# Last attention layer and experts of a decoder: receptances, a quad's addition and the first experts in another order

## What was changed

It moves work within the programs of four engines and adds or removes no computation. On ACT, quad 0's receptance moves from the middle of the attention of quad 2 to its end, and quad 3's moves from the place behind the gelu of expert 5 to the place behind that of expert 9; quad 3's output is evicted behind the gelu of expert 1 instead of expert 0. On DVE, the addition of the down product of quad 3 with its statistics goes ahead of the four scans of quad 2, and half of its normal tiles behind the first of them; POOL makes the other half ahead of its first `aug` addition. POOL adds quad 0's receptance behind its `aug` additions. On PE, the first product of expert 1 and the second product of expert 0 go ahead of the output product of quad 3. The maximum of quad 0's router scores goes ahead of `apply`, and the last statistics move into the experts of quad 1.

```diff
--- before.py
+++ after.py
@@ -2878,13 +2878,13 @@
             pe.wait_ge(G.loaded["l3_moe"], 16)
             rate(0)
             first(0, 0)
-            for j in range(QUAD):
-                project(LAST, j)
+            first(0, 1)
             for q in range(NQ):
                 for e in range(E):
                     second(q, e)
                     if (q, e) == (0, 0):
-                        first(0, 1)
+                        for j in range(QUAD):
+                            project(LAST, j)
                     if e + 2 < E:
                         first(q, e + 2)
                     elif q < LAST:
@@ -2949,7 +2949,7 @@
                     nc.scalar.activation(aug[:, c, :], q_sb[:, c, :], ACT.Sigmoid, scale=w["aug"][:, c:c + 1]).then_inc(aug_set, 1)
                 act.wait_ge(s_made, q + 1)
                 nc.scalar.copy(s_row[:], G.ps[0:H, S_BANK, :]).then_inc(s_copied, 1)
-                if q > 1:
+                if q == LAST:
                     receptance(q - 2)
                 act.wait_ge(shifted, q + 1)
                 nc.scalar.activation(probs[:], probs[:], ACT.Exp, scale=DH ** -0.5).then_inc(exped, 1)
@@ -2971,6 +2971,8 @@
                         silu(q + 2, c - 1)
                 if q + 2 < NQ:
                     silu(q + 2, 3)
+                if q == LAST - 1:
+                    receptance(0)
 
             def take_tokens(q):
                 act.wait_ge(m_turned, q + 1)
@@ -3023,12 +3025,14 @@
                 for e in range(E):
                     gelu(q, e)
                     if (q, e) == (0, 0):
+                        exponentials(0)
+                    if (q, e) == (0, 1):
                         take_out(LAST)
-                        exponentials(0)
                     if e == 5:
                         take_gates(q)
                     if (q, e) == (0, 5):
                         receptance(LAST - 1)
+                    if (q, e) == (0, 9):
                         receptance(LAST)
                     if e == 10 and q < LAST:
                         take_tokens(q + 1)
@@ -3269,14 +3273,18 @@
                     round_x(f + 1)
                 if q == LAST:
                     stats(q - 1)
+                if f == LAST:
+                    add_down(f)
                 scan(q, 0)
+                if f == LAST:
+                    normals(f)
                 scan(q, 1)
-                if f < NQ:
+                if f < LAST:
                     add_down(f)
                 if f + 1 < NQ:
                     times_gate(f + 1, 0)
                 scan(q, 2)
-                if f < NQ:
+                if f < LAST:
                     normals(f)
                 if f + 1 < NQ:
                     times_gate(f + 1, 1)
@@ -3284,9 +3292,10 @@
                 if f + 1 < NQ:
                     times_gate(f + 1, 2)
                     times_gate(f + 1, 3)
+                if q == LAST:
+                    below_max(0)
                 if q > 0:
                     apply(q - 1)
-            below_max(0)
             for q in range(NQ):
                 best_two(q)
                 for e in range(E):
@@ -3303,7 +3312,7 @@
                         attended_spreads(LAST)
                     if (q, e) == (0, 9):
                         received_spreads(LAST - 1)
-                    if (q, e) == (0, 10):
+                    if (q, e) == (1, 1):
                         received_spreads(LAST)
                     if e == 1 and q > 0:
                         close(q - 1)
@@ -3390,18 +3399,22 @@
                     shifts(q - 2)
                 if q == LAST:
                     received_normals(0)
-                if q > 1:
+                if q == LAST:
                     receive(q - 2)
                 if q > 0:
                     out_scale(q - 1)
                 if f + 1 < NQ:
                     scale_x_up(f + 1)
+                if f == LAST:
+                    attended_normals(f)
                 add_aug(q, 0)
                 add_aug(q, 1)
-                if f < NQ:
+                if f < LAST:
                     attended_normals(f)
                 add_aug(q, 2)
                 add_aug(q, 3)
+                if f == LAST:
+                    receive(0)
                 if q > 0:
                     add_out(q - 1)
             received_normals(LAST - 2)
```

## What the kernel has to compute

```python
x = x + _L2_ffn_ref(_layernorm(x), ...)           # fp4 rounding, gate/up, down
x = x + _L3_attn_ref(_layernorm(x), ...)          # linear attention: a scan over tokens
x = x + _L3_xattn_ref(_layernorm(x), ctx, ctx, w, u)
x = x + _L3_ffn_ref(_layernorm(x), ...)           # 14 experts, two best per token

def _L3_attn_ref(x, Wq, bq, Wk, bk, Wv, bv, Wo, bo, alpha, aug_param, ln_scale, ln_bias):
    q, k, v = ...                                  # 8 heads of 64
    decay = sigmoid(alpha)
    def step(state, qkv):
        attn = softmax(einsum('bhd,bhd->bh', q_t, k_t) * scale, axis=-1)
        new_state = decay * state + (1.0 - decay) * attn[..., None] * v_t
        return (new_state, new_state)
    states = lax.scan(step, init, (q, k, v))
    aug = sigmoid(q * aug_param)
    out = (q * states + aug).reshape(b, s, h * d) @ Wo + bo
    return layernorm(out) * ln_scale + ln_bias

def _L3_xattn_ref(r, k, v, w, u):
    wkv = ...                                      # needs only ctx, made earlier
    return sigmoid(r) * wkv                        # sigmoid(r): the receptance

def _L3_ffn_ref(h, gate_w, w1, b1, w2, b2):
    probs = softmax(x @ gate_w.T); top2_p, top2_i = top_k(probs, 2)
    hh = gelu(einsum('nd,edf->nef', x, w1) + b1)   # every expert for every token
    all_out = einsum('nef,efd->ned', hh, w2) + b2
    ...                                            # weighted sum of the two best
    return clip(x + moe_out, -100.0, 100.0)
```

## The kernel as it stood

| what | value |
|---|---|
| median of 3 runs | 1717.16 us (1716.86 to 1717.72) |
| the profiled execution: its time, its span | 1709.27 us, 1707.2 us |
| busy PE / DVE / ACT / POOL over the span | 87% / 68% / 53% / 42% |
| PE busy, mean granted clock, 1490 to 1515 us | 20.34 us of 25, 0.94 |
| PE busy, mean granted clock, 1515 to 1540 us | 20.87 us of 25, 0.85 |
| PE busy, mean granted clock, 1540 to 1565 us | 25.00 us of 25, 1.00 |
| PE's longest wait for ACT (L2857 for L2992), 1400 to 1545 us | 8.8 us, once |

### One profiled run, no edit

One profiled execution on the slowest core, in us unless ns is written; L12 is line 12 of the kernel. 1 busy time (PEld: TensorE's weight loads), 2 busy tenths in 40 slices (PEclk: granted clock), 3 DMA queues, 4 the chain that ended last, 5 costly groups with the idle time before them and its releaser, 6 DMA issues. The chain is left out here.

```text
span 1707.2 us, 28841 instructions
## 1 busy us (share of the span) xinstructions
PE 1489.2 (87%) x9987; PEld 959.8 (56%) x9987; DVE 1163.2 (68%) x2480; ACT 900.7 (53%) x2612; POOL 714.1 (42%) x677
## 2 busy tenths in 40 slices
PE   4999785869889999888899888999986886879998
PEld 2665544545567775553343335888864443557776
DVE  4898574369867775555898897777767886644443
ACT  2675342247677772225776764777752443444443
POOL 2556351032455441414898895333351244431000
PEclk9999995989999999988999999999997998989999
DMA  7000000000000000020000000000000000000000
GB/s 289 1 2 1 1 2 1 0 1 2 2 1 2 2 2 1 1 89 0 1 1 0 1 1 1 2 2 2 1 1 1 1 1 0 1 1 7 7 7 7
DMA packets 3165, 18.95 MB, mean 11 GB/s; under 512 B 592, under 2 KB 720, under 8 KB 2256
## 3 DMA queue, kind: packets, MB, share of 16 engines
q1 hardware_dynamic: 3024, 17.14, 2.5%
HBM read 16.09 MB, written 1.05 MB: 10 GB/s over the span
## 5 line engine op out<-in xcount | busy, mean ns | idle before, releaser
L827 POOL TENSOR_TENSOR l_xattn_probs<-l_xattn_probs,l_xattn_recip 128x512 f32<-128x512 f32 x128 | 133.1, 1040 | 223.2 <-DVE l_xattn_recip L766 222.7
L999 ACT ACTIVATE l_attn_probs<-ps,l_attn_neg_max 128x128 f32<-128x128 f32 x512 | 144.7, 383 | 76.8 <-DVE l_attn_neg_max L1048 76.8
L2547 POOL TENSOR_TENSOR l_mamba_hc<-l_mamba_h,l_mamba_c 128x512 f32<-128x512 f32 x128 | 158.9, 1267 | 0.0
L2449 DVE TENSOR_TENSOR_SCAN l_mamba_h<-ps,l_mamba_dBx 128x512 f32<-128x512 f32 x128 | 152.5, 1211 | 1.8 <-ACT ps L2346 0.7
L2219 PE MATMUL ps<-l_mamba_hc,w_const 128*128 128x512 f32 x256 | 136.6, 637 | 19.4 <-POOL l_mamba_hc L2547 16.5
L3212 DVE SCALAR_TENSOR_TENSOR xn<-ps,l_gates,xn 128x128 f32<-128x128 f32 x224 | 63.1, 344 | 116.8 <-PE ps L2857 116.6
L761 DVE COPY l_xattn_probsT<-ps 128x512 f32<-128x512 f32 x128 | 87.9, 687 | 71.5 <-PE ps L613 71.5
L2992 ACT ACTIVATE wkv<-ps,w_early 128x512 f32<-128x512 f32 x112 | 70.7, 683 | 114.5 <-PE ps L2846 114.4
L2857 PEld LDWEIGHTS ps<-w_early,wkv 128*128 128x128 f32 x896 | 109.0, 194 | 28.6 <-issue 18.7
L2857 PE MATMUL ps<-w_early,wkv 128*128 128x128 f32 x896 | 111.1, 277 | 8.8 <-ACT wkv L2992 8.8
L712 ACT ACTIVATE l_xattn_probs<-ps,l_xattn_neg_max 128x128 f32<-128x128 f32 x256 | 91.7, 389 | 41.5 <-DVE l_xattn_neg_max L756 41.5
(11 more groups left out here) (524 smaller groups left out, 3630.3 us busy)
## 6 DMA issues: line engine op xcount, KB each, us to landing
w_early<-in_l_moe SPq DMA_DIRECT2D x1, 3669.0 KB, 12.1
w_l_xattn<-in_l_xattn SPq DMA_DIRECT2D x1, 2176.0 KB, 22.6
w_early<-in_l_xattn SPq DMA_DIRECT2D x1, 1890.0 KB, 14.6
w_l_attn<-in_l_attn SPq DMA_DIRECT2D x1, 1242.0 KB, 25.1
ctx<-in_ctx SPq DMA_DIRECT2D x1, 1088.0 KB, 10.5
x<-in_x SPq DMA_DIRECT2D x2, 512.0 KB, 4.2
ctxT<-in_ctxT SPq DMA_DIRECT2D x1, 1024.0 KB, 8.4
out_x<-x SPq DMA_DIRECT2D x4, 256.0 KB, 2.9
```

What stands on the lines that cost most here:

```text
L827: nc.gpsimd.tensor_tensor(probs[:, D % 2, n, :, :], probs[:, D % 2, n, :, :], along(recip[:, D % 2, n, :], [P, HALF, P]), ALU.mult).then_i ...
L999: ins = nc.scalar.activation(probs[:, t % 4, g, :], S_of(t)[:, g * P:(g + 1) * P], ACT.Exp, bias=neg_max[:, t % 2, g:g + 1], accum_out=total)
L2449: nc.vector.tensor_tensor_scan(flat(h[:, t % 2, half, :, :]), G.ps[:, DA_BANK[half], :], flat(dBx[:, t % 2, half, :, :]), 0.0, ALU.mult, A ...
L2547: nc.gpsimd.tensor_tensor(heads4(hc[:, t % 4, half, :]), h[:, t % 2, half, :, :], c_sb[:, t % 3, :, :], ALU.mult).then_inc((hc0_set, hc1_s ...
```

## On the chip

The edit saved 1.7% of the run time.

The changed kernel takes 1687.57 us (median of 4 runs, 1686.46 to 1691.33) beside 1717.01 us for the kernel before on the same chip (median of 4, 1715.46 to 1717.72). The ratio is 0.9834 with a 95% interval of 0.9816 to 0.9851: faster by 29.4 us between the medians, by 28.5 us (25.6 to 31.6) by the ratio.

The account below looks back on a forecast made before the run. The prediction took TensorE to set the pace in the experts, idle and then slow where the change acts. Its terms, 10.4 + 6 + 5.4, about 22 us, taken from 1717.2 gave 1695 us, range 1688 to 1705.

Parts of the forecast that it names:

- the receptance of quad 3: Behind expert 5: TensorE's 8.80 us wait and a slow product behind it go; nearly all 10.4 us come back.
- The slack behind expert 9: GpSimd's addition ends about 3 us before ScalarE asks; receptances of about 4.2 us each stay just under the slack.
- The output product of quad 3: Expert products fill TensorE's 4.20 us wait and keep the clock up (product 6.11 us before, usually 3.84): 6 us.
- The attention of quad 2: Moved receptance of quad 0 about 2.9 us, early normal tiles of quad 3 another 2.5 us: together 5.4 us.
- the receptance of quad 0: In quad 2's attention: without it and its table load, the exponentials and all behind come about 2.9 us earlier.
- The second half: In quad 2's attention: quad 3's normal tiles made early shrink the 6.55 us wait before its turn: 2.5 us.
- The way to a slower time: At expert 9: table loads and a moved wait slow TensorE, early additions delay scans; about 1721 us, chance 0.03 for slower.

Follow-up runs that it names:

- the attention part alone: Kernel before with quad 0's receptance at the end of quad 2 and quad 3's addition and normal tiles ahead of the scans: 1704.18 us beside 1713.83, ratio 0.9952.
- the experts first alone: Kernel before with expert 1's first and expert 0's second product ahead of quad 3's output product: 1706.99 us beside 1713.83, ratio 0.9955.

## Review

### Why the prediction was right in its parts and short in its total

The prediction was 1695 us, 1688 to 1705, as a sum of 22 us won in three places. The measured median of 1687.57 is 0.4 us below the range; the mechanisms were those that it named, and the stretch that the change touches became 23.7 us shorter.

**Main cause: the receptance of quad 3 no longer holds up ScalarE in the experts.** The receptance is the sigmoid that ScalarE makes of a quad before GpSimd adds it. The prediction gave 10.4 us: TensorE's wait of 8.80 us and 1.60 us of a product on the slow clock. Measured 10.37 us, from 33.11 to 22.74 between the second products of experts 1 and 7; with this receptance moved alone the same stretch also took 22.74 us, and the kernel was 9.3 us faster (5.5 to 13.2). What ScalarE had waited for was the buffer that GpSimd gives back when it has added quad 2's receptance. In GpSimd's program the work on quad 3's shift (the offset in the layernorm ahead of its receptance) stands ahead of that addition, and this work waited for VectorE, whose statistics of quad 3 stand behind its gather of expert 5. In the kernel before:

```profile
1510.57 1.02 POOL L245 TENSOR_TENSOR rs<-rs,neg_half 128x4 f32<-128x4 f32 x1 [3.24 <-DVE rs L239]
1512.16 1.26 POOL L3368 TENSOR_TENSOR l_r<-l_r,ctxT 128x512 f32<-128x512 f32 x1
1513.50 1.26 POOL L3369 TENSOR_TENSOR x<-x,l_r 128x512 f32<-128x512 f32 x1
```

Another order on GpSimd alone was not tried. By these rows it could have won about 2.7 us of the wait (an estimate): quad 3's receptance needs the shift too, which is set at 1512.20 us, and ScalarE went on at 1514.86. The slack behind expert 9 was judged rightly: GpSimd's addition ends 4.1 us before ScalarE asks there, and the two further table loads of 1.28 us made no product of TensorE wait. The Trainium skill, "ScalarE: Activation LUTs", section "What ACT_TABLE_LOAD costs", gives a switch 2.66 us, load and drain together. The trace doesn't show the second half: the load starts within 0.03 us of the end of the operation ahead (1491.66 and 1491.68 us) and the sigmoid within 0.01 us of the load's end.

**The output product of quad 3.** The prediction gave 6 us for expert products in place of a 4.20 us wait and for a product back at the full clock. Measured 6.25 us, in the change and with this part alone. Alone, TensorE's wait at expert 6 stayed 8.80 us, and 1.4 us were given back in slower products behind it.

**The attention of quad 2 was mis-sized: 5.4 us forecast, 7.1 measured.** The prediction counted the receptance of quad 0, moved to the end of this attention, and its table load, 1.65 and 1.28 us, as 2.9 us. Moved alone it won 6.3 us by the time TensorE transposes quad 3: 4.4 in front of the down product, since ScalarE had also stood still for GpSimd's shift and the exponentials' table now loads ahead of the wait, and nearly 2 more behind it, where TensorE, after 0.49 us of waiting instead of 4.87, ran the down product at its full clock. The second half, quad 3's addition and normalized tiles made early, was put at 2.5 us. It won 3.0, alone and beside the moved receptance: with both, TensorE's products for the queries and keys of quad 3 started 9.3 us earlier. But from there to its products for the attention scores of quad 3, 2.2 us were given back (12.8 us instead of 10.6), and the prediction had no term for that. About 0.9 us of it is idle time of TensorE: GpSimd's addition of the moved receptance runs against VectorE's normalization of the output, which took 4.11 us instead of 2.06 and held up the product with the queries. The other 1.3 us are the same products done at a lower granted clock, 0.80 instead of 0.86; what lowered it is not shown.

**The rest of the difference is not in the change's stretch.** 22 us were taken off the timed median, 1717.2, while the profiled execution of that kernel took 1709.27. The traces put the scatter mostly ahead of the change: there the same computation took between 1407.84 and 1417.57 us in eight traces. The spans of the two profiled executions differ by 22.3 us: 23.7 won in the stretch, 1.5 lost ahead of it. Repeated on another occasion the change measured 26.7 us (19.5 to 33.9). That the 29.4 us of the first comparison hold some 5 us of this scatter is argued, not shown, since the timed executions left no trace. It is supported by this: the four executions of the kernel before in that comparison lie between 1715.46 and 1717.72 us, and 44 others of the same kernel between 1703.67 and 1722.60. The stretch itself scatters too: with quad 3's receptance moved alone it lost 3.2 us at places which that move doesn't touch, and how often the kernel before loses them is not known.

**The way to a slower time did not come.** It was that ScalarE's wait would come again behind expert 9 and hold TensorE up there. The second product of expert 10 started without a wait.

### What to carry to other kernels

An engine that works in order should meet an instruction whose input comes late only where the instructions behind it can wait: find what the late input needs, count when that lands, and place the request behind it, as here four experts later. Fill a wait of TensorE with work that is ready, and count the slow products behind the wait as part of its price: of the 10.4 us at the receptance 1.6 were such. Forecast the difference from the stretch that changes, trace against trace, before you set it against a timed median that scatters by more than the term in question.

### What the runs showed of the hardware

- VectorE's four 128x128 `TENSOR_SCALAR` that normalize the output took 2.06 us when GpSimd ran one addition beside them (the kernel before) and 4.11 us when it ran three back to back (the attention part alone). The Trainium skill, "SBUF — State Buffer", section "Terms", says that VectorE and GpSimd hold a shared port pair in turn for whole instructions, and the loser blocks. The trace agrees: a single tile was under way through the whole of 1435.90 to 1436.90, 1437.30 to 1438.20 and 1438.60 to 1439.50 us, one within each addition, and the third addition ended at 1439.57 us, the four tiles at 1439.65.
- TensorE's granted clock differs between executions of the same code. These are windows of the kernel before and then of the kernel with the receptance of quad 3 moved alone, whose program is the same there (window, its us, busy us and instructions of PE, PEld, DVE, ACT, POOL, then PE's granted clock, DMA share, GB/s):

```profile
300.00:400.00 100.00, 81.33 (x545) 49.62 (x545) 55.08 (x106) 40.17 (x126) 19.19 (x30) 0.91 0.00 1
400.00:500.00 100.00, 86.94 (x843) 57.14 (x840) 79.80 (x142) 69.92 (x264) 44.95 (x67) 0.97 0.01 1
```

```profile
300.00:400.00 100.00, 82.00 (x516) 49.90 (x516) 51.99 (x100) 38.64 (x118) 19.20 (x30) 0.86 0.00 1
400.00:500.00 100.00, 87.94 (x828) 56.48 (x827) 77.40 (x137) 67.13 (x250) 40.75 (x63) 0.93 0.01 1
```

  The second does fewer products in the same time and reaches the scores of quad 2 9.7 us later. These windows hold only a part of that: the kernel with the experts first alone also has 0.86 and 0.93 here and comes 3.8 us later. A lower mean is a longer share of the time at 1.2 instead of 2.4 GHz; in short windows the clock stands at the one or the other, as in the attention part alone at 0.50 from 1435.90 to 1436.90 us and at 1.00 from 1438.60 to 1439.50.
